# Matmuls on the identity ahead of TensorE's first work, and the first mask row written next to the split of x

## The chip, the cores and the metric

The kernel runs as one program on all eight cores of one Trainium2 chip. Each core computes two of the sixteen batches from load to store, and no core waits for another. The metric is device time in microseconds (us), taken on the slowest core; lower is better.

## The reference

Per batch there is an x (256 tokens by 512) and a context (256 by 512), and four attention layers follow each other on x:

```
layer 0: q, k, v = W x + b (x read as 256 channels by 512 positions), 16 heads of 16
         a = softmax(where(mask, q k^T * 0.25, -inf))
         x = instance_norm(x) * sqrt(relu(a (v*v) - (a v)^2)) + a v
layer 1: x = x + tanh(gate) * (attention(x Wq, layer_norm(ctx) Wk, Wv) Wo)
layer 2: attention with layer norms, then a gelu feed-forward of width 2048
layer 3: grouped attention with an additive mask, add, layer norm
```

The change touches only the start of layer 0. All arithmetic is in float32, and each product of a projection is made of three matmuls on a high and a low part.

## The kernel before, in words

**Units.** The work is cut into ten attention units. Layer 0 has four of them (unit 0 and 1 are the two halves of the heads of batch 0), each with 512 keys.

**The order.** Every engine walks over one list of operations and picks out its own. The list comes from a table: each operation has a due time, and `make_script` (L208) sorts by it. The times only set the order. What really starts an operation is its semaphores, and each engine's queue is strictly in order, SyncE's DMA queue too.

**The start of unit 0.** Loads of context, x, mask bytes and biases go out on SyncE, the three layer 0 weights on ScalarE's queue. ScalarE makes the high part of each weight third (`WS`), VectorE the low part (L1304), and VectorE splits the context (L1266, L1269) and x (L1295, L1298). TensorE then projects (`do_job`, L275): K and Q of unit 0 (six matmuls of 512 columns each), V of unit 0 (24 matmuls of 128 columns), and K and Q of unit 1.

K and Q go from PSUM to `natural` on ScalarE (L922, two activations), GpSimd makes the low part (L1348), SyncE stores both to `bounce` in HBM (L1539) and loads them back, rearranged, into `key_stack` (six DMAs, L1566) and `query_stack` (three, L1580). Right behind these, SyncE copies the mask row into partition 96 of `key_stack` (L1636). It has to wait until VectorE has written the row (`do_mask`, L1227), which in VectorE's order stands behind the evacuation of V into `values` (L1138) and the cast of the query mask (L1312).

**The first scores.** `stacks_ready` makes TensorE's first scores matmul (L619) wait for both stacks, for the mask row (`m_moved`) and for constants. The first ten scores then alternate with VectorE's maxima (L1076) over two PSUM banks; after them come the two row matmuls (L637), and then transposed scores (L658) beside scores, and the exponentials on ScalarE.

`identr_done` says that VectorE has written the identity `IDR` (L1272), its first instruction.

Of the kernel before, what the change touches and what calls it, by code (L numbers as in the profile page):

```python
# [12 lines left out]
P = 128  # L13
# [82 lines left out]
def value_jobs(u):  # L96
# [18 lines left out]


EVENTS = [
    (-86.235, "ctx_load", 0), (-85.789, "x", 0), (-85.69, "WL", "w0"), (-82.046, "WS", "w0", 1), (-71.092, "stacks", 0), (-67.434, "split_ctx", 0),
    (-67.23, "onehot", 0, 0), (-62.341, "mask_load", 0), (-57.449, "consts", 0), (-55.94, "WS", "w0", 0), (-54.947, "onehot", 0, 1),
    (-54.866, "split_x", 0), (-51.021, "onehot", 0, 2), (-48.943, "onehot", 0, 3), (-46.847, "norm_mask", 0), (-44.517, "J", 0, "K"),  # L120
    (-44.115, "J", 0, "Q"), (-43.836, "stacks", 1), (-39.838, "onehot", 1, 0), (-38.247, "ones", 1), (-35.036, "WS", "w0", 2), (-34.402, "J", 0, "V"),
    (-34.357, "norm0", 0), (-34.063, "stack", 0, "K"), (-29.723, "onehot", 1, 1), (-27.45, "onehot", 1, 2), (-19.268, "stack", 0, "Q"),
    (-18.63, "mask", 0), (-16.764, "J", 1, "K"), (-15.475, "onehot", 1, 3), (-12.464, "WL", "k1"), (-12.443, "J", 1, "Q"), (-9.049, "norm_sum", 0, 0),
    (-6.357, "norm_sum", 0, 1), (-4.875, "x", 1), (-4.177, "norm_sum", 0, 2), (4.146, "stack", 1, "Q"), (4.554, "stack", 1, "K"),
    (7.701, "ctx_load", 1), (8.761, "ones", 2), (15.634, "WL", "v1"), (18.475, "mask", 1), (20.946, "J", 1, "V"), (22.902, "WS", "k1", 1),
    (24.485, "split_ctx", 1), (24.561, "consts", 1), (25.421, "tanh"), (26.242, "norm_sum", 0, 3), (27.929, "ctx_load", 2), (28.624, "WS", "k1", 3),
# [153 lines left out]
def build(nc, A, out):  # L280
# [20 lines left out]
    for n, op in enumerate(script):  # L301
# [25 lines left out]
        elif kind == "J":  # L327
            _, u, job = op
# [42 lines left out]
    V = pl.new("values", [P, 2, 1024], F32)  # L371
# [221 lines left out]
    with nc.Block() as block:  # L593
        @block.tensor
        def _(pe):
# [204 lines left out]
            def do_proj(m, b):  # L800
# [10 lines left out]
                                         lambda _, h: w[:, h, 1, :], 1, start=m == 0, stop=m == HT - 1)  # L811
                last.then_inc(proj_done[b], 1)

            def stacks_ready(u, s):

                name = UNITS[u][0].name
                half = s // 2 if name in (1, 2) else 0
                for job in {0: ("K", "Q"), 3: ("K0", "Q0") if s == 0 else ("Q1",)}.get(name, (f"K{half}", f"Q{half}")):
                    pe.wait_ge(*stack_moves(u, job))
                if s:  # L820
                    return
                pe.wait_ge(m_moved[u % 2], mask_moves(u))
                if u < 2:
                    pe.wait_ge(stack_ones, u + 1)
                    pe.wait_ge(onehot_done, 4 * u + 4)
                    pe.wait_ge(consts_set, 1)
                    pe.wait_ge(identr_done, 1)
                if u in (4, 5):
                    pe.wait_ge(stack_ones, u - 1)
                if name == 3:  # L830
                    pe.wait_ge(mk_lo, u - 7)

            for op in script:
                if op[0] == "S":
                    do_scores(*op[1:])
                elif op[0] == "T":
                    do_scores_t(*op[1:])
                elif op[0] == "R":
                    do_rows(*op[1:])
                elif op[0] == "A":  # L840
                    do_attend(*op[1:])
                elif op[0] == "P":
                    do_job(*op[1:], 0)
                elif op[0] == "J":
                    do_job(*op[1:], 1 if ("P",) + op[1:] in at else None)
                elif op[0] == "fc":
                    do_fc(*op[1:])
                elif op[0] == "proj":
                    do_proj(*op[1:])
# [196 lines left out]
        def _(dve):  # L1046
# [226 lines left out]
            for op in script:  # L1273
# [27 lines left out]
                elif op[0] == "WS" and op[1] == "w0":  # L1301
# [1 line left out]
                    dve.wait_ge(w_hi, n + 1)  # L1303
                    dve.tensor_tensor(WA[:, LO, part], WA_RAW[:, LO, part], f32(WA[:, HI, part]),  # L1304
                                      ALU.subtract).then_inc(w0_lo, 1)
                elif op[0] == "mask":
                    do_mask(op[1])
                elif op[0] == "norm0" and op[1] % 2 == 0:
                    b = op[1] // 2
# [450 lines left out]
```

## Time and profile before

| | us |
|---|---|
| median of 3 runs | 641.96 (637.33 to 657.44) |
| time of the profiled execution | 637.76 |
| its span on the slowest core (core 2) | 635.7 |
| shortest span of a core (core 1) | 624.9 |
| TensorE busy on core 2 | 580.7 (91%) |
| VectorE, ScalarE, GpSimd busy | 384.4, 340.8, 294.4 |
| granted TensorE clock, mean of core 2 | 0.975 |

The span runs from the first to the last instruction of a core; the time of the execution has 2.1 us more than the longest span. The page of the profile shows one core, the slowest. The granted clock is a share of full speed: 1.00 is 2.4 GHz, 0.50 is 1.2 GHz. Before the first event of the clock in a core's record the profile prints 1.00, whatever the clock was; there the durations of the matmuls tell it. Busy times of matmuls overlap their neighbours a little, so the distance between two starts is the better measure of a matmul in a stream.

### The profile page before, as it was taken

How to read it: one execution, taken by the hardware profiler on the slowest of the kernel's cores; microseconds unless marked ns; L12 is line 12 of the kernel's file. 1: busy time of each engine (PE TensorE's matmuls, PEld its weight loads, DVE VectorE, ACT ScalarE, POOL GpSimd, SP SyncE). 2: the span in 40 equal slices, each digit the busy share in tenths (PEclk: the TensorE clock that was granted, in tenths of full speed). 3: DMA queues.
4: the chain of work that ended last, by engine and by line, in shares of the span. 5: the costliest groups of instructions: out<-in, count | busy, mean ns of one | idle time of the engine just before them, and what ended most of it. 6: DMA issues, size and time to landing. Idle time of an engine off the chain costs nothing.

```text
span 635.7 us, 12037 instructions; the slowest of 8 cores (624.9 to 635.7 us)
## 1 busy us (share of the span) xinstructions
PE 580.7 (91%) x4664; PEld 442.6 (70%) x4664; DVE 384.4 (60%) x806; ACT 340.8 (54%) x615; POOL 294.4 (46%) x269
## 2 busy tenths in 40 slices
PE   1769999999999998989997899999999899999995
PEld 1636656566577666778885676899999777777763
DVE  3256687776766464335376579844743356776775
ACT  3445567576776576646636647453442434544450
POOL 4630234347146116795413753555742133954462
PEclk9968999999999999999998999999999979999998
DMA  6692325217323524884657566242530611600001
GB/s 128 155 257 53 98 78 103 66 44 159 92 80 112 153 58 148 251 218 128 185 148 214 140 162 192 34 156 84 144 91 1 167 35 67 166 1 2 1 27 41
DMA packets 50712, 70.50 MB, mean 111 GB/s; under 512 B 6764, under 2 KB 21696, under 8 KB 50656
## 3 DMA queue, kind: packets, MB, share of 16 engines
q1 hardware_dynamic: 43504, 57.94, 35.2%
q10 hardware_dynamic: 7152, 11.80, 6.2%
q8 instruction: 37, 0.61, 0.4%
q14 instruction: 19, 0.16, 0.1%
HBM read 51.22 MB, written 16.25 MB: 106 GB/s over the span
## 4 chain that ended last, share of the span: by engine, by line
PE 69%; DMA 8%; POOL 6%; ACT 5%; DVE 4%; SPq 3%; issue 3%; DVEq 0%; ACTq 0%; POOLq 0%
PE jobs L275 16%; PE attended L690 15%; PE scores_t L658 8%; PE scores L619 8%; PE scores_t L275 7%; PE scores_t L653 5%; PE scores L275 3%; PE attended L275 3%; DMA weights_a_raw<-w_wq 3%; PE scores_t L637 2%; ACT probs L866 2%; DMA key_stack<-bounce 2%; SPq L1590 2%; DVE minus_max L1076 1%; DMA query_stack<-bounce 1%
## 5 line engine op out<-in xcount | busy, mean ns | idle before, releaser
L866 ACT ACTIVATE probs<-scores_t 128x512 f32<-128x512 f32 x256 | 146.4, 598 | 115.8 <-PE scores_t L658 110.3
L1076 DVE TENSOR_REDUCE minus_max<-scores 128x1 fp32r<-128x512 f32 (+1 forms) x192 | 125.6, 680 | 68.8 <-PE scores L619 68.4
L619 PE MATMUL scores<-key_stack,query_stack 97*128 97x512 f32 (+2 forms) x384 | 112.0, 352 | 12.2 <-issue 4.8
L658 PEld LDWEIGHTS scores_t<-query_stack,key_stack 101*128 101x128 f32 (+1 forms) x512 | 90.0, 192 | 35.5 <-ACT probs L866 14.5
L658 PE MATMUL scores_t<-query_stack,key_stack 101*128 101x256 f32 (+1 forms) x512 | 108.4, 297 | 4.7 <-ACT probs L866 3.8
L1085 DVE RECIPROCAL reciprocals<-attended 128x128 f32<-128x128 f32 x80 | 74.2, 941 | 40.1 <-PE attended L690 39.9
L619 PEld LDWEIGHTS scores<-key_stack,query_stack 97*128 97x128 f32 (+1 forms) x384 | 65.5, 194 | 34.2 <-DVE minus_max L1076 17.3
L690 PE MATMUL attended<-probs,values 128*32 128x256 f32 x1024 | 69.7, 390 | 3.3 <-ACT probs L866 3.0
L1066 DVE CUSTOM_DVE_ANT_0 scores<-scores,mask_clamped 128x256 f32<-128x256 f32 x128 | 51.6, 449 | 32.9 <-PE scores L619 32.4
L1348 POOL TENSOR_TENSOR natural<-natural 128x512 fp32r<-128x512 f32 (+1 forms) x28 | 35.1, 1255 | 62.6 <-ACT natural L922 46.0
L1363 POOL TENSOR_TENSOR probs_halved<-probs 128x512 f32<-128x512 f32 x32 | 41.0, 1285 | 26.9 <-PE attended L690 15.7
L886 ACT ACTIVATE query_stack<-scores_t 5x512 fp32r<-5x512 f32 (+2 forms) x48 | 35.2, 732 | 33.0 <-PE scores_t L637 32.3
L1524 POOL TENSOR_TENSOR ff_hidden_split<-ff_hidden_split_raw,ff_hidden_split 128x256 fp32r<-128x256 f32 x32 | 28.7, 905 | 50.9 <-DVE ff_hidden_split L1334 50.9
L690 PE MATMUL attended<-probs,ones 128*32 128x256 f32 x768 | 51.9, 388 | 0.0
L275 PEld LDWEIGHTS scores_t<-ff_x_split,ff_chunk 128*128 128x128 f32 x384 | 48.6, 191 | 2.1 <-POOL ff_x_split L1348 0.6
L275 PE MATMUL scores_t<-ff_x_split,ff_chunk 128*128 128x256 f32 x384 | 49.6, 283 | 0.2 <-POOL ff_x_split L1348 0.2
L690 PEld LDWEIGHTS attended<-probs,values 128*32 128x32 f32 x1024 | 27.1, 110 | 25.0 <-ACT probs L866 5.7
L653 PE MATMUL scores_t<-key_stack,ident_r 128*128 128x512 f32 x128 | 42.9, 416 | 0.7 <-ACT query_stack L886 0.5
L1329 DVE TENSOR_TENSOR ff_chunk<-ff_chunk_raw,ff_chunk 128x512 fp32r<-128x512 f32 x32 | 29.3, 939 | 22.1 <-ACT ff_chunk L990 22.0
L1001 ACT ACTIVATE ff_hidden_split_raw<-scores_t,fcb 128x256 f32<-128x256 f32 x32 | 15.2, 480 | 46.7 <-PE scores_t L275 46.7
L275 PE MATMUL jobs<-x_split,weights_a 128*128 128x256 f32 (+1 forms) x216 | 33.2, 304 | 1.9 <-DVE x_split L1298 1.4
L690 PEld LDWEIGHTS attended<-probs,ones 128*32 128x32 f32 x768 | 21.5, 110 | 16.9 <-issue 4.2
(183 smaller groups left out, 983.2 us busy)
## 6 DMA issues: line engine op xcount, KB each, us to landing
bounce<-natural SPq DMA_DIRECT2D x28, 512.0 KB, 3.7
query_stack<-bounce SPq DMA_DIRECT2D x48, 256.0 KB, 4.8
key_stack<-bounce SPq DMA_DIRECT2D x24, 256.0 KB, 5.3
ff_chunk_raw<-w_fc SPq DMA_DIRECT2D x16, 256.0 KB, 3.2
ff_chunk_raw<-w_proj SPq DMA_DIRECT2D x16, 256.0 KB, 3.5
key_stack<-bounce SPq DMA_DIRECT2D x24, 128.0 KB, 5.8
ctx_raw<-ctx SPq DMA_DIRECT2D x4, 512.0 KB, 5.7
weights_b_raw<-w_wk ACTq DMA_DIRECT2D x2, 1024.0 KB, 6.5
```

The source lines that it names most:

```text
L275: last = pe.matmul(out, lhs(k, a), rhs(k, b), start=start and k == 0 and n == 0, stop=stop and k == depth - 1 and n == 2)
L619: last = pe.matmul(SB[:, n % 2, i * layer.keys:(i + 1) * layer.keys], stack_q(u, depth, qt, q0 + i * P, P), keys, start=True, stop=True)
L653: pe.matmul(bank, IDR[:, :], mask_split(par)[:, h].rearrange("p k n -> p (k n)"), start=h == HI, stop=False)
L658: last = pe.matmul(bank[:, kk * TOK:(kk + 1) * TOK], KS[0:layer.depth, par, blk, (k % 2) * P:(k % 2 + 1) * P], stack_q(u, layer.depth, qt, ...
L690: last = pe.matmul(OB[32 * c:32 * c + 32, g % 2, (1 - part) * TOK:(2 - part) * TOK], lhs, rhs, start=s % layer.out_steps == 0 and kk == 0 ...
L866: act.activation(PR[:, steps[u, s] % 2, j, :], AB[:, v % 2, :], ACT.Exp, scale=layer.scale).then_inc(act_done, 1)
L886: act.activation(dst, src, ACT.Copy).then_inc(act_done, 1)
L1066: last = dve.tensor_tensor_reduce(out=o, in0=o, in1=mask_clamped(u % 2)[:, 0, i, :], scale=-1.0, scalar=3.0e38, op0=ALU.add, op1=ALU.min, ...
L1076: dve.tensor_reduce(dst, src, AX.X, ALU.max, negate=True).then_inc(maxima_done, 1)
L1085: dve.reciprocal(RC[:, cols], OB[:, g % 2, cols]).then_inc(recip_done, 1)
L1348: pool.tensor_tensor(d(LO), d(RAW), f32(d(HI)), ALU.subtract).then_inc(lo_done, 1)
L1363: last = pool.tensor_tensor(halved_probs(u)[:, c:c + 2, :], probs[:, c:c + 2, 0:TOK], probs[:, c:c + 2, TOK:2 * TOK], ALU.add)
```

## The change

VectorE writes the mask row of unit 0 right behind the split of x; the later rows stay where they are. TensorE gets three runs of matmuls on the identity: 72 ahead of everything, 12 behind Q of unit 0, and 16 behind Q of unit 1. Each multiplies the 128x128 identity by itself into the first 128 columns of a scores bank, which the first real scores overwrite; they wait only for the identity.

```diff
 EVENTS = [
+    (-87.235, "warm", 0, 72), (-86.235, "ctx_load", 0), ...
-    (-54.866, "split_x", 0), (-51.021, "onehot", 0, 2), ...
+    (-54.866, "split_x", 0), (-54.856, "mask_row", 0), (-51.021, "onehot", 0, 2), ...
-    (-44.115, "J", 0, "Q"), (-43.836, "stacks", 1), ...
+    (-44.115, "J", 0, "Q"), (-44.105, "warm", 1, 12), (-43.836, "stacks", 1), ...
-    (-12.443, "J", 1, "Q"), (-9.049, "norm_sum", 0, 0), ...
+    (-12.443, "J", 1, "Q"), (-10.63, "warm", 2, 16), (-9.049, "norm_sum", 0, 0), ...
...
+            def do_warm(n):
+
+                pe.wait_ge(identr_done, 1)
+                for _ in range(n):
+                    pe.matmul(SB[:, 0, 0:P], IDR[:, :], IDR[:, :], start=True, stop=True)
...
+                elif op[0] == "warm":
+                    do_warm(op[2])
...
-                elif op[0] == "mask":
+                elif op[0] == "mask_row" or op[0] == "mask" and op[1]:
                     do_mask(op[1])
```

TensorE's order from the start of the program, before (each row is a line of the kernel, its operation, out<-in, shape and count):

```order
L275 MATMUL jobs<-ctx_split,weights_a 128x512 x6
L275 MATMUL jobs<-x_split,weights_a 128x512 x6
L275 MATMUL jobs<-weights_a,ctx_split 128x128 x24
L275 MATMUL jobs<-ctx_split,weights_a 128x512 x6
L275 MATMUL jobs<-x_split,weights_a 128x512 x6
L619 MATMUL scores<-key_stack,query_stack 128x512 x9
```

and now:

```order
L819 MATMUL scores<-ident_r 128x128 x72
L276 MATMUL jobs<-ctx_split,weights_a 128x512 x6
L276 MATMUL jobs<-x_split,weights_a 128x512 x6
L819 MATMUL scores<-ident_r 128x128 x12
L276 MATMUL jobs<-weights_a,ctx_split 128x128 x24
L276 MATMUL jobs<-ctx_split,weights_a 128x512 x6
L276 MATMUL jobs<-x_split,weights_a 128x512 x6
L819 MATMUL scores<-ident_r 128x128 x16
L620 MATMUL scores<-key_stack,query_stack 128x512 x9
```

The three runs stand in TensorE's own queue: the projection of K now comes behind 72 matmuls, V behind 12 more, the first scores behind 16 more. Nothing else of TensorE moved.

VectorE's order at the same place, before:

```order
L1295 CAST x_split<-x 128x1024
L1298 TENSOR_TENSOR x_split<-x,x_split 128x1024
L1304 TENSOR_TENSOR weights_a<-weights_a_raw,weights_a 128x512
L1138 TENSOR_TENSOR values<-jobs,value_bias 128x8x16 x4
L1312 CAST query_mask<-query_mask_bytes 128x512
L1227 TENSOR_SCALAR mask_row<-mask_bytes 1x512
```

and now:

```order
L1304 CAST x_split<-x 128x1024
L1307 TENSOR_TENSOR x_split<-x,x_split 128x1024
L1236 TENSOR_SCALAR mask_row<-mask_bytes 1x512
L1313 TENSOR_TENSOR weights_a<-weights_a_raw,weights_a 128x512
L1147 TENSOR_TENSOR values<-jobs,value_bias 128x8x16 x4
L1321 CAST query_mask<-query_mask_bytes 128x512
```

The mask row moved ahead of three groups, so it no longer stands behind V. The orders of SyncE, ScalarE and GpSimd are as before.

## Rows read from the trace of the kernel before

**Rows 1.** Spans and clocks of all cores: the slowest.
```profile
core 2: 635.7 us, clock 0.975
```

**Rows 2.** Chain of waits of core 2, 0 to 60: start, us, what.
```profile
26.44 7.34 DMA query_stack<-bounce
33.78 3.20 issue
36.98 0.54 PE scores L619
```

**Rows 3.** Waits of SyncE's queue, core 2, 0 to 50.
```profile
SPq L1636 <- DVE mask_row L1227: 3.9, 1, 3.9
```

**Rows 4.** Timeline, core 2, 0 to 50: start, us, engine, line, operation [idle before].
```profile
1.70 0.52 DVE L1272 CAST ident_r<-ident 128x128 fp32r<-128x128 f32 x1 [1.70 <-POOL onehot L1421]
...
11.95 2.90 PE L275 MATMUL jobs<-ctx_split,weights_a 128*128 128x512 f32 x6 [11.95 <-DVE ctx_split L1269]
...
14.90 1.23 DVE L1298 TENSOR_TENSOR x_split<-x,x_split 128x1024 fp32r<-128x1024 f32 x1
...
16.52 1.26 ACT L922 ACTIVATE natural<-jobs,bk 128x512 fp32r<-128x512 f32 x2
17.87 1.28 POOL L1348 TENSOR_TENSOR natural<-natural 128x512 fp32r<-128x512 f32 x1 [10.20 <-ACT natural L922]
19.18 3.04 SPq L1539 DMA_DIRECT2D bounce<-natural  x2
...
22.33 3.12 SPq L1566 DMA_DIRECT2D key_stack<-bounce  x6
22.98 5.38 PE L275 MATMUL jobs<-weights_a,ctx_split 128*128 128x128 f32 x24 [3.81 <-DVE weights_a L1304]
...
28.16 2.65 PE L275 MATMUL jobs<-ctx_split,weights_a 128*128 128x512 f32 x6
...
29.65 1.15 DVE L1227 TENSOR_SCALAR mask_row<-mask_bytes 1x512 fp32r<-1x512 uint8 x1
...
30.65 1.56 PE L275 MATMUL jobs<-x_split,weights_a 128*128 128x512 f32 x6
...
30.83 0.75 SPq L1636 DMA_DIRECT2D key_stack<-mask_row  x1
```

**Rows 5.** Timeline of TensorE on core 3, 0 to 52.
```profile
9.58 2.90 PE L275 MATMUL jobs<-ctx_split,weights_a 128*128 128x512 f32 x6 [9.58 <-DVE ctx_split L1269]
12.27 1.75 PE L275 MATMUL jobs<-x_split,weights_a 128*128 128x512 f32 x6
```

**Rows 6.** Timeline of TensorE on core 4, 0 to 52.
```profile
19.53 5.38 PE L275 MATMUL jobs<-weights_a,ctx_split 128*128 128x128 f32 x24 [3.81 <-DVE weights_a L1304]
24.71 2.87 PE L275 MATMUL jobs<-ctx_split,weights_a 128*128 128x512 f32 x6
27.38 2.12 PE L275 MATMUL jobs<-x_split,weights_a 128*128 128x512 f32 x6
```

**Rows 7.** Timeline of TensorE on core 2, 60 to 110.
```profile
68.42 2.79 PE L275 MATMUL jobs<-weights_a,ctx_split 128*128 128x128 f32 x24
```

**Rows 8.** Stretches, core 2: busy of PE, PEld, DVE, ACT, POOL, granted clock, DMA.
```profile
37.00:43.00 6.00, 5.11 (x8) 1.97 (x8) 4.52 (x8) 0.00 (x0) 0.57 (x1) 0.52 0.80 226
43.00:51.00 8.00, 7.90 (x34) 6.11 (x38) 6.12 (x10) 4.17 (x7) 0.00 (x0) 0.51 1.04 195
```

**Rows 9.** Timeline, core 2: two of the first scores pairs and a maxima pair.
```profile
38.36 1.39 PE L619 MATMUL scores<-key_stack,query_stack 97*128 97x512 f32 x2 [0.43 <-DVE minus_max L1076]
...
39.19 1.29 DVE L1076 TENSOR_REDUCE minus_max<-scores 128x1 fp32r<-128x512 f32 x2 [0.29 <-PE scores L619]
...
39.94 1.40 PE L619 MATMUL scores<-key_stack,query_stack 97*128 97x512 f32 x2 [0.19 <-DVE minus_max L1076]
```

**Rows 10.** Chain of waits of core 5, 0 to 45.
```profile
25.80 6.41 DMA query_stack<-bounce
```

More of the change, by code:

```diff
@@ L117 @@
 EVENTS = [
[L118 to L125, printed above, removed]
@@ L126 @@
-    (24.485, "split_ctx", 1), (24.561, "consts", 1), (25.421, "tanh"), (26.242, "norm_sum", 0, 3), (27.929, "ctx_load", 2), (28.624, "WS", "k1", 3),
[6 rows of a table removed]
+    (-87.235, "warm", 0, 72), (-86.235, "ctx_load", 0), (-85.789, "x", 0), (-85.69, "WL", "w0"), (-82.046, "WS", "w0", 1), (-71.092, "stacks", 0),
+    (-67.434, "split_ctx", 0), (-67.23, "onehot", 0, 0), (-62.341, "mask_load", 0), (-57.449, "consts", 0), (-55.94, "WS", "w0", 0),
+    (-54.947, "onehot", 0, 1), (-54.866, "split_x", 0), (-54.856, "mask_row", 0), (-51.021, "onehot", 0, 2), (-48.943, "onehot", 0, 3),
@@ new lines @@
+    (-46.847, "norm_mask", 0), (-44.517, "J", 0, "K"), (-44.115, "J", 0, "Q"), (-44.105, "warm", 1, 12), (-43.836, "stacks", 1),
+    (-39.838, "onehot", 1, 0), (-38.247, "ones", 1), (-35.036, "WS", "w0", 2), (-34.402, "J", 0, "V"), (-34.357, "norm0", 0),
+    (-34.063, "stack", 0, "K"), (-29.723, "onehot", 1, 1), (-27.45, "onehot", 1, 2), (-19.268, "stack", 0, "Q"), (-18.63, "mask", 0),
+    (-16.764, "J", 1, "K"), (-15.475, "onehot", 1, 3), (-12.464, "WL", "k1"), (-12.443, "J", 1, "Q"), (-10.63, "warm", 2, 16),
@@ L133 @@
+    (-9.049, "norm_sum", 0, 0), (-6.357, "norm_sum", 0, 1), (-4.875, "x", 1), (-4.177, "norm_sum", 0, 2), (4.146, "stack", 1, "Q"),
+    (4.554, "stack", 1, "K"), (7.701, "ctx_load", 1), (8.761, "ones", 2), (15.634, "WL", "v1"), (18.475, "mask", 1), (20.946, "J", 1, "V"),
+    (22.902, "WS", "k1", 1), (24.485, "split_ctx", 1), (24.561, "consts", 1), (25.421, "tanh"), (26.242, "norm_sum", 0, 3), (27.929, "ctx_load", 2),
[6 rows of a table added]
     (90.936, "J", 4, "CT0"), (92.602, "norm_sum", 1, 1), (94.96, "WS", "q1", 2), (95.571, "norm_sum", 1, 2), (99.175, "norm_sum", 1, 3),
```

12 rows, old and new, of the table EVENTS are left out of this document.

## The prediction

> **What bounds the kernel now.** First the spans of the cores: core 2 is the slowest and sets the time [rows 1]; its span of 635.7 us with 2.06 us around it is the profiled 637.76. TensorE is busy for 91% of it, so a delay ahead of its first scores is paid once, at the end, unless something behind has slack for it. I count all of it.
>
> Then the chain of waits at the start. It runs through the loads of the query stack, which land at 33.78, and then shows 3.20 us in which TensorE waits for nothing that the chain names, until the first scores at 36.98 [rows 2]. What is missing is the mask row: SyncE waited 3.9 us for VectorE before it could issue that copy [rows 3], issued it at 30.83, 6.15 us before the first scores [rows 4], and the first scores wait for it. VectorE wrote the row only at 29.65, behind V [rows 4].
>
> Last the clock. TensorE's first score stretch runs at 0.50 to 0.52 from 37 to 51 [rows 8]. So the kernel has two losses here, a late mask row and a low clock, and the change aims at both. What I look for is what the identity matmuls do to the queue in which they stand.
>
> **The mask row.** VectorE ends the split of x at 16.13, and the row takes 1.15 us: ready at 17.3, before SyncE asks for it. VectorE's next work, the low part of the third weight, comes after 22 us, so this costs nothing there; the cover is gone only if the mask bytes land after 22, and they were asked for before 2 us. SyncE would then issue the copy 3.9 us earlier, at 26.9; with the same 6.15 us it lands at 33.1, before the query stack at 33.8. Alone this step moves the first scores from 36.98 to 33.8: **3.2 us won**. Bounds: 0 (the copy lands as late as before for the traffic) and 3.2, since the query stack is late next. I take 3.2.
>
> **The 72 identity matmuls.** They start when the identity is there, 1.70 + 0.52 = 2.2, say 2.3. Their price is the dispute. V has the same form, 128 columns and 128x128 weights for each matmul: 24 of them from 22.98 to 28.16, 0.216 us each [rows 4], and again 0.216 on core 4, from 19.53 to 24.71 [rows 6]. At the high level it is 2.79 / 24 = 0.116 [rows 7]. And V leaves the clock where it is: on core 4 the K behind it still takes 2.67 from start to start, 0.44 for each 512 columns, and only Q gets shorter (2.12) [rows 6]. Six 512-column matmuls right before Q did bring the high level on core 3: 2.90 for K, 1.75 for Q [rows 5]. So the rows say that a stream like V does not raise the clock in its 5.2 us, and a stream of 512 columns does in about 3. I take 0.216 for all 72: 15.5 us, until 17.8. Bounds: all at 0.116, until 10.7, hidden before K at 11.95; or 17.8. I take the upper end, since the nearest row, V, has exactly this form.
>
> The Trainium skill, "TensorE: Matmul & The Clock Gate", Back-to-back issue gap, gives about 81 ns for a sustained 128-column matmul with its weight load; by that the run would end near 8 us, an estimate, and would cost K nothing. The trace disagrees (216 and 116 ns); Weight-path perf modes of that page says that the fast weight load is not used for FP32.
>
> **What waits for K.** K was ready at 11.95 and now begins at 17.8, ends 2.9 later, 20.7. Its way on, from rows 4: ScalarE's evacuation to the store is 16.52 to 19.18, 2.7; from the store to the key stack's loads is 19.18 to 22.33, 3.15. That gives the store at 23.4 and the loads at 26.6, where they were at 22.33: 4.3 later. (ScalarE took K at 16.52 although K had ended at 14.85, so part of the 5.9 us by which K is late was slack.) From there to the last load of the query stack is 22.33 to 26.44 [rows 2, 4], 4.1: now 30.7. It landed 7.34 later [rows 2], on core 5 6.41 [rows 10]: 38.0, or 37.1. Q comes right behind K, ends by 23.4, is stored by 26.4 and is not last. The mask copy goes out behind the query stack, near 31.1, and lands at 37.3, under the stack's landing. So the first scores come at 38.0 instead of 36.98: the delay of 4.3 less the 3.2 won, **1.0 us lost**.
>
> **The 12 and the 16, and the clock.** V began 3.8 us after Q's end (16.27 + 2.90 to 22.98), by ScalarE's and VectorE's work on the third weight. With Q's end at 22.2 to 23.4 it begins at 26.0 to 27.2, and the 12 (2.6 or 1.4 us) lie in that gap: nothing. From V's start to Q of unit 1's end were 9.2 us (22.98 to 30.65 + 1.56); then come the 16, 1.9 at the high and 3.5 at the low level. TensorE is free at 26.6 + 9.2 + 1.9 = 37.7, just under 38.0: nothing, with bounds 0 and the third rival's price. If the clock is high when the scores begin, what is there to win? The pairs of scores are 1.58 apart, and VectorE needs 1.29 of that [rows 9]: at most 0.29 for each of five pairs, 1.5. From 43 to 51 TensorE is busy 7.90 and VectorE 6.12 [rows 8]: at most 1.9 more. But in the first stretch the alternation with VectorE leaves TensorE little to do, the low clock did not rise in its 6 us, and at the high level the matmuls would fill still less of it. I take **0.5 us won**, bounds 0 and 3.4.
>
> **Sum.** 637.76 + 1.0 - 0.5 = 638.3 on the profile's own scale. The slowest core stays one of the late ones: K now begins at 17.8 on all eight, so the early ones lose more, but core 1 had 10.8 us to spare. The median of the runs shown, 641.96, is 4.2 above the profiled execution, the fastest run 0.4 below it. A new median can fall anywhere there; I go by the middle of 637.33 and 641.96, 639.6, which is 1.9 above the profiled one: **640**.
>
> **Rivals**, on the profile's scale, with 1.9 added in brackets.
>
> *The clock follows the identity run.* If it rose as under K on core 3, after some 2.7 us, the run would be 12 at 0.216 and 60 at 0.116, and end at 11.9: K is not late. ScalarE took K at 16.52 for its own reasons, so the store and key stack stay as they are, and the whole gain is the mask row's 3.2 and 0 to 3.4 for the scores: 631.2 to 634.6, centre 633 (635). For it: V is only 5.2 us long, and 72 are three times that. Against it: V raised it on neither core 2 nor core 4 [rows 4, 6]. The Trainium skill stands on this side: in What you observe, on the same TensorE page, a run of sixty-four 128-column bf16 matmuls drops from 107 to 56 ns each on its way. No run here has shown that yet. Chance 0.2.
>
> *The late start, but warm scores.* The first scores come at 38.0 directly behind the 16 and keep the high level: 1.0 - 3.4 = 2.4 won, 635.4 (637). For it: no idle time is left before them. Against it: the alternation. Chance 0.1.
>
> *TensorE's queue holds the scores.* V, K, Q and the 16 stand in one queue ahead of the first scores. At the low level throughout they take 5.18 + 2.67 + 2.9 + 3.5 = 14.2 from 27.2 on: 41.4, where the stacks landed at 38.0. It decides from the point where that sum passes 38.0. Then the first scores are 4.4 late: 642.2 (644). For it: a gap of 2 to 3 us before V in which the clock can fall, and V does not raise it. Against it: K and Q of unit 1 got faster on cores 2 and 4 [rows 4, 6]. It is the side on which the change makes the kernel slower. Chance 0.2.
>
> **Numbers.** The forecast, 634.5 to 641 on the profile's scale, has 0.5; the rivals 0.2, 0.1 and 0.2. The range, 633.5 to 645 in measured medians, takes in the centre of the first rival and the third, and leaves out the far end of the first and a median above all of these. About 2% (12.8 us) is what a measurement of this kernel can tell from no change; none of the cases is that large: same 0.95, faster 0.03, slower 0.02.
>
> **What would show it.** Right: 72 matmuls from 2.3 to about 17.8, 0.216 apart; K beginning at 17.8 on all cores; the key stack's loads at 26.6; the mask copy right behind the query stack's loads, with no wait of SyncE for VectorE; first scores near 38 on all cores alike. Wrong: the run ending before 12, or the starts of its matmuls falling to 0.12 apart; first scores before 35; scores pairs 1.3 apart with the clock at 1.00 after them. The forecast also fails if the landing of the stacks, now asked for by eight cores at one moment, is much longer than 7.3.

## The result and the profile after

The changed kernel takes 642.29 us (median of 20 executions, 639.45 to 702.17), the kernel before 638.66 beside it (635.90 to 700.24). The ratio is 1.0065, interval 1.0045 to 1.0085: **4.2 us slower**, with bounds of 2.9 and 5.4. That is below the 2% at which a verdict is given, and well outside the uncertainty of the comparison. I had forecast 0.5 us slower on the profile's scale and a median of 640.0. In some executions of either kernel the cores of a die run at a lower clock and the time is some per cent longer; medians and extremes above take them in, while ratios and mean spans use the others alone, called undisturbed below.

The spans of the cores, against 635.7 on core 2 and 624.9 on core 1 before [rows 1]:

```profile
core 1: 632.7 us, clock 0.975
core 2: 632.6 us, clock 0.977
core 3: 646.6 us, clock 0.956
core 7: 629.2 us, clock 0.979
```

Core 3, which had 626.0 before, is now the longest by far; core 1 is 7.8 longer and core 2 shorter than before. Here is the start of core 3 (timeline: start, us, engine, line, operation):

```profile
2.27 15.62 PE L819 MATMUL scores<-ident_r 128*128 128x128 f32 x72 [2.27 <-DVE ident_r L1281]
12.93 0.42 DVE L1236 TENSOR_SCALAR mask_row<-mask_bytes 1x512 fp32r<-1x512 uint8 x1
17.70 2.79 PE L276 MATMUL jobs<-ctx_split,weights_a 128*128 128x512 f32 x6
...
21.70 1.45 PE L819 MATMUL scores<-ident_r 128*128 128x128 f32 x12
25.67 4.13 PE L276 MATMUL jobs<-weights_a,ctx_split 128*128 128x128 f32 x24 [2.52 <-DVE weights_a L1313]
26.40 2.67 SPq L1575 DMA_DIRECT2D key_stack<-bounce  x6
...
30.58 0.77 SPq L1645 DMA_DIRECT2D key_stack<-mask_row  x1
...
34.41 1.90 PE L819 MATMUL scores<-ident_r 128*128 128x128 f32 x16
38.02 0.70 PE L620 MATMUL scores<-key_stack,query_stack 97*128 97x512 f32 x2 [1.71 <-DMA query_stack<-bounce]
```

Set beside [rows 4, 5]: the 72 are there, 0.21 apart from the second to the last on all eight cores (V has 0.216), and the clock stays low through all of them; K begins at 17.7 on all eight; the mask row is written before K is even projected, and its copy goes out right behind the query stack. SyncE's queue has no wait for VectorE in this stretch any more (3.9 us in [rows 3]). It waits for GpSimd, that is for K and Q, as it did before, and longer: 25.7 us where core 3 had 18.2.

```profile
SPq L1548 <- POOL natural L1357: 25.7, 4, 19.1
```

The chain of waits of core 3 now begins with the identity run and leaves 0.4 us between the landing of the query stack (37.64) and the scores (38.02), where [rows 2] had 3.20:

```profile
2.27 15.62 PE scores L819 x72
17.90 2.60 PE jobs L276 x6
...
23.25 3.07 DMA bounce<-natural
...
30.05 7.59 DMA query_stack<-bounce
```

So the steps at the start went much as I had priced them. What differs is how many cores they went so for. First scores by core:

| core | 0 | 1 | 2 | 3 | 4 | 5 | 6 | 7 | mean |
|---|---|---|---|---|---|---|---|---|---|
| before | 36.47 | 33.10 | 36.98 | 33.49 | 32.52 | 35.75 | 33.80 | 35.82 | 34.74 |
| changed | 38.67 | 38.59 | 38.41 | 38.02 | 37.79 | 38.98 | 38.22 | 37.51 | 38.27 |

The four cores that were late (0, 2, 5, 7) lost 2.1 us, the four early ones 4.9, all together **3.5 us in the mean**, close to what the time lost.

### The profile page after: what moved, and what is told of

The parts are those of the page before. It is cut to its first block, busy times and chain, and to the rows that moved or that the text cites. A ratio compares the mean times of both kernels' runs of the same rounds, so it can differ in the third digit from the quotient of the medians.

```text
span 646.6 us, 12237 instructions; the slowest of 8 cores (629.2 to 646.6 us)
## 1 busy us (share of the span) xinstructions
PE 605.6 (94%) x4764; PEld 467.7 (72%) x4764; DVE 384.4 (59%) x806; ACT 340.7 (53%) x615; POOL 294.5 (46%) x269
## 4 chain that ended last, share of the span: by engine, by line
PE 73%; DMA 6%; ACT 6%; POOL 5%; DVE 3%; issue 3%; SPq 2%; DVEq 0%; POOLq 0%; ACTq 0%
PE jobs L276 17%; PE attended L691 14%; PE scores_t L659 9%; PE scores L620 9%; PE scores_t L276 7%; PE scores_t L654 5%; PE scores L276 3%; PE attended L276 3%; PE scores L819 2%; ACT probs L875 2%; PE scores_t L638 2%; DMA weights_a_raw<-w_wq 2%; DMA key_stack<-bounce 1%; DVE minus_max L1085 1%; DMA mask_bytes<-key_mask 1%
## 5 line engine op out<-in xcount | busy, mean ns | idle before, releaser
L620 PE MATMUL scores<-key_stack,query_stack 97*128 97x512 f32 (+2 forms) x384 | 113.5, 356 | 9.0 <-DVE minus_max L1085 4.4
L659 PEld LDWEIGHTS scores_t<-query_stack,key_stack 101*128 101x128 f32 (+1 forms) x512 | 91.9, 197 | 37.7 <-ACT probs L875 14.2
L659 PE MATMUL scores_t<-query_stack,key_stack 101*128 101x256 f32 (+1 forms) x512 | 111.1, 303 | 6.0 <-ACT probs L875 3.3
L620 PEld LDWEIGHTS scores<-key_stack,query_stack 97*128 97x128 f32 (+1 forms) x384 | 66.9, 199 | 30.9 <-DVE minus_max L1085 17.7
L1075 DVE CUSTOM_DVE_ANT_0 scores<-scores,mask_clamped 128x256 f32<-128x256 f32 x128 | 51.6, 449 | 32.7 <-PE scores L620 32.0
L1338 DVE TENSOR_TENSOR ff_chunk<-ff_chunk_raw,ff_chunk 128x512 fp32r<-128x512 f32 x32 | 27.5, 884 | 22.7 <-ACT ff_chunk L999 22.7
L276 PE MATMUL jobs<-x_split,weights_a 128*128 128x256 f32 (+1 forms) x216 | 34.5, 313 | 0.3 <-POOL x_split L1357 0.3
```

What stands on the lines that cost most here:

```text
L276: last = pe.matmul(out, lhs(k, a), rhs(k, b), start=start and k == 0 and n == 0, stop=stop and k == depth - 1 and n == 2)
L620: last = pe.matmul(SB[:, n % 2, i * layer.keys:(i + 1) * layer.keys], stack_q(u, depth, qt, q0 + i * P, P), keys, start=True, stop=True)
L659: last = pe.matmul(bank[:, kk * TOK:(kk + 1) * TOK], KS[0:layer.depth, par, blk, (k % 2) * P:(k % 2 + 1) * P], stack_q(u, layer.depth, qt, ...
L1075: last = dve.tensor_tensor_reduce(out=o, in0=o, in1=mask_clamped(u % 2)[:, 0, i, :], scale=-1.0, scalar=3.0e38, op0=ALU.add, op1=ALU.min, ...
```

## Is any core the slowest? What all executions say

The prediction had dismissed the early cores: "core 1 had 10.8 us to spare". Every execution reports the span and clock of each core, so this can be read without a new kernel. Over the 88 undisturbed executions of the kernel before that ran beside the experiments, core 0 to core 7 were the longest in 7, 14, 10, 18, 8, 11, 10 and 10 of them. The means of the cores lie between 630.8 and 633.2; one core varies from execution to execution by 4.0 (standard deviation). Core 1, with 624.9 in the profile, has 633.1 in the mean and was the longest in 14. Its 10.8 us were for the most part the luck of one execution.

The kernels' profiled executions, 14 of them with 8 cores each, show where the luck comes from. I fitted the span of these 112 cores to two numbers: when the first scores start, and for how many us the clock is low between 55 and 620 us (a stretch at a share in between the two levels counts by its share).

span = 585.8 + 1.11 x first scores + 0.51 x low clock; left over 2.1 us (the spans themselves vary by 5.2).

A late start is paid in full, whatever core it is (1.11, uncertain by 0.13; 1.3, uncertain by 0.35, when only cores of one kernel are compared with each other). The low clock later is paid by half, as the two levels of 2.4 and 1.2 GHz would have it, and it has nothing to do with the start (correlation -0.005). The low clock lay between 3.4 and 34 us; core 3 had 34.1 of it after the change, which is what its 646.6 is made of, and core 2 had 13.7 before. So the longest of eight is a draw from eight similar cores plus the start that all share, and what moves the time is the mean of the starts.

## The experiments

Each ratio is to the kernel before, run beside it. Two measures stand beside the ratio below: the mean over the cores of the first scores in the profiled execution, and the mean of the eight spans over all undisturbed executions, which is steadier than the longest span. "Added" counts matmuls added to TensorE's program.

| kernel | added | ratio to before (95%) | first scores | mean span |
|---|---|---|---|---|
| before | 0 | 1 | 34.7 | 632.0 |
| the change | 100 | 1.0065 (1.0045 to 1.0085) | 38.3 | 634.9 |
| mask row alone | 0 | 0.9976 (0.9950 to 1.0001) | 32.7 | 630.2 |
| 72 alone | 72 | 1.0146 (1.0105 to 1.0187) | 40.0 | 640.6 |
| without the 72 | 28 | 1.0023 (0.9996 to 1.0050) | 32.0 | 632.2 |
| 18 wide for the 72 | 46 | 1.0033 (1.0007 to 1.0059) | 32.0 | 633.1 |
| mask row, 28 small | 28 | 1.0023 (0.9992 to 1.0054) | 32.3 | 631.9 |
| the change, 72 small | 100 | 0.9994 (0.9963 to 1.0024) | 33.0 | 630.0 |
| the change, mask row late | 100 | 1.0106 (1.0067 to 1.0144) | 39.9 | 638.0 |
| fill behind scores, wide run ahead | 100 | 0.9956 (0.9928 to 0.9984) | 33.2 | 628.2 |
| 41 of the 72 whole | 100 | 0.9999 (0.9971 to 1.0028) | 32.8 | 631.3 |
| fill behind scores alone | 100 | 0.9945 (0.9918 to 0.9973) | 31.8 | 628.3 |
| mask row, 100 small | 100 | 0.9968 (0.9934 to 1.0002) | 31.7 | 630.5 |
| mask row, 156 small | 156 | 1.0021 (0.9992 to 1.0049) | 32.0 | 632.4 |

The experiments ran in three groups, after the runs of the change itself. The kernel before had a mean span of 631.7 beside the first four, 631.7 beside the next four, and 632.6 beside the last four; its 632.0 in the table is the mean of all. A mean span is uncertain by 0.7 to 1.4 against it, so differences under 1 us between two rows are not to be read.

**The mask row alone.** The three runs are taken out of the table of events:

```diff
-    (-87.235, "warm", 0, 72),
-    (-44.105, "warm", 1, 12),
-    (-10.63, "warm", 2, 16),
```

> The early mask row alone, no identity matmuls. Theory A (the step priced in the prediction, counted on every core): K and V stay where they were before, SyncE issues the mask copy right behind the query stack's loads, and the first scores come with the landing of the query stack, about 30 to 34 us, mean of the eight cores near 32 where it was 34.7; time 2.5 to 3.2 us below the kernel before. Rival B (the copy lands as late as before whatever its issue, or the gain is eaten by slack behind): no change within 1 us.

The first scores came 2.0 us earlier in the mean, and the time fell by 1.5, less than the 2.5 to 3.2 expected; the interval of the ratio just takes in no change, the mean span is 1.5 shorter, uncertain by 0.8. The step was priced at 3.2 on core 2. In the kernel before, the first scores come 1.9 to 3.8 us after the query stack has landed, 2.8 in the mean of the cores.

**The 72 alone.** The mask row back in its old place, the 12 and the 16 out:

```diff
-    (-54.856, "mask_row", 0),
-    (-44.105, "warm", 1, 12),
-    (-10.63, "warm", 2, 16),
```

> The run of 72 alone, mask row late as before, no 12 and no 16. Theory A (the time follows the mean of the first scores over all eight cores, since any of them can be the slowest): K at 17.7 on all, V near 26, mask row near 32, first scores near 39 on all cores, 4 to 4.5 us above the former mean of 34.7; time 4 to 5 us above before. Theory of the prediction (only the cores that were late before count): 2 us above before. Rival C (the loss comes later in the kernel from something else of the change): no change or under 1 us.

It cost 9.3 us, twice the 4 to 5 expected and more than the 5.3 us by which the first scores moved. SyncE waits for the mask row again, since the row stands behind a V that has itself become late (waits of SyncE's queue, core 3):

```profile
SPq L1647 <- DVE mask_row L1238: 1.4, 1, 1.4
```

The other 4 us are not explained by the start. I come to them below.

**Without the 72.** The same as the change but for the first run:

```diff
-    (-87.235, "warm", 0, 72),
```

> The change without the run of 72, so mask row early, 12 and 16 kept. Theory A: the 12 lie in a gap before V, the 16 end before the stacks land, so the time is that of the early mask row alone, 2.5 to 3.2 us below before, and 6 to 7 us below the whole change. Rival C: if the 12 and 16 or the mask row carry the loss, it stays as slow as the whole change, 4 us above before.

The start did what was expected, 32.0 in the mean, and the time did not: 1.5 us above before (0.3 below to 3.2 above) instead of 2.5 to 3.2 below. Something behind the start had taken time back. With the 4 us of the 72 alone, this was a miss of my new theory.

**18 wide matmuls for the 72.** Each has 512 columns, so the run has the columns of the 72 in a quarter of the instructions, and it ends before K on every core:

```diff
-    (-87.235, "warm", 0, 72),
+    (-87.235, "warm", 0, 18),
...
+                    if at_ in (0,):
+                        pe.matmul(OB[:, 0, :], IDR[:, :], IDR[:, :].unsqueeze(1).to_broadcast([P, 4, P]), start=True, stop=True)
```

> The run of 72 matmuls of 128 columns is made 18 of 512 columns (the same 9216 columns, the identity read four times over), 12 and 16 as in the change, mask row early. Theory A (the 128-column run is paced by its weight loads and keeps the clock low, a wide run raises it): 18 take 0.43 us each at the low level, the clock rises in the run, it ends by 10 us, K and Q run at the high level (1.5 us each); first scores as in the early mask row alone, time 2.5 to 3.5 us below before. Rival D (any run of matmuls ahead raises the clock no more than the 72 did): K still takes 2.9, and the run ends at 10.0.

This run does raise the clock, where the 72 did not (TensorE, core 3):

```profile
2.27 7.10 PE L820 MATMUL attended<-ident_r 128*128 128x512 f32 x18 [2.27 <-DVE ident_r L1284]
9.58 1.63 PE L276 MATMUL jobs<-ctx_split,weights_a 128*128 128x512 f32 x6 [0.20 <-issue]
...
18.40 5.38 PE L276 MATMUL jobs<-weights_a,ctx_split 128*128 128x128 f32 x24 [2.87 <-DVE weights_a L1316]
```

K takes 1.63 instead of 2.90 [rows 5] there. On cores 2 and 5 K begins at 12.29 and 12.15, 2.9 and 4.1 us behind the run; the granted clock has fallen again by then, at 11.6 and 12.1, and K takes 2.90. On core 3 V is back at the low level after two gaps, and over the cores the first scores, at 32.0, are no earlier than without it: behind K and Q the way goes through ScalarE, GpSimd and two DMAs, and 1.3 us of TensorE is hidden there. And again the time was worse than the start.

**28 small matmuls.** Here no work is added, only instructions: behind Q of unit 0 stand 28 matmuls of 8 columns, and nothing else is added but the early mask row.

```diff
-    (-87.235, "warm", 0, 72),
-    (-44.105, "warm", 1, 12),
-    (-10.63, "warm", 2, 16),
+    (-44.105, "warm", 1, 28),
...
+                    elif at_ in (1,):
+                        pe.matmul(SB[0:8, 0, 0:8], IDR[:, 0:8], IDR[:, 0:8], start=True, stop=True)
```

> Early mask row, and 28 matmuls of 8 columns by 8 weights columns behind Q of unit 0, where TensorE idles: as many instructions as the 12 and the 16, next to no work. Theory F (the count of TensorE's instructions sets where its next block of program is fetched; with 28 more the fetch falls beside the last gather of the moments near 96 us, which lands 2.7 us after its issue instead of 2.0, TensorE idles 1.0 to 1.5 us before the row matmuls of unit 2 instead of 0.5, and on some cores the clock falls there): landing 2.6 or more, from V of unit 1 to V of unit 2 (units counted from 1) 40 to 41 us on most cores instead of 38.3, time about 2 us above the early mask row alone. Rival G (the idle comes from the 12 and 16 as work, or from the earlier start): gap 0.5 us and time as with the mask row alone.

The loss is there again: 1.0023 against 0.9976 for the mask row alone, and 1.8 us in the mean span. So it belongs to the instructions added, not to the work or the clock at the start. What it is stands in the section on the hardware.

**The change with 72 small ones.** The number of instructions is that of the change; the first run ends at 4.3 instead of 17.8:

```diff
+                    elif at_ in (0,):
+                        pe.matmul(SB[0:8, 0, 0:8], IDR[:, 0:8], IDR[:, 0:8], start=True, stop=True)
```

> The change with the 72 at the front made 8 columns wide: the same 100 added matmuls and instruction count, the run over by about 6 us. Theory A: K is no longer late, first scores mean near 32 instead of 38.3. Theory F: the fetch falls where it did in the change, so the gather lands 2.0 us after issue, no clock fall near 105. Together the time is 4 to 6 us below the whole change, 1.5 to 3 us below the kernel before. Against F: if it is as slow as the change without the 72 (0.2% above before), the count of instructions doesn't matter.

This is the clean measure of the 72, with the number of instructions held: first scores 5.2 us later, mean span 4.9 us longer, ratio 1.0065 against 0.9994. The whole loss of the change is the time that K waits. Against the kernel before, the 1.5 to 3 us expected did not come: the ratio is no different from 1, the mean span 1.7 shorter, and the first scores were at 33.0, not 32.

**The change with the mask row late.**

```diff
-    (-54.856, "mask_row", 0),
```

> The whole change but for the mask row, which stays behind V. First scores wait for V at 26, its evacuation and the copy: 39.5 to 41.5, 1.7 us behind the change; same instruction count as the change, so theory F has no clock fall near 110. Time 1.5 to 2.5 us above the change, about 1.0% above before, and 3 us below the 72 alone. Rival: as slow as the 72 alone (1.5% above), then the loss there is the late mask row and not the fetch.

The first scores came 1.6 us later than in the change, the time is 2.6 us longer (1.0106 against 1.0065), 3.1 in the mean span. So the early row is worth its 2 us also inside the change. Against the 72 alone, which starts equally late (39.9 and 40.0), this kernel is 2.6 us shorter, although it has 28 matmuls more.

**A fill behind the scores.** What the change wanted, a high clock in the scores, can be had in the gaps themselves. Behind each of the first ten scores matmuls stands one 512-column matmul on the identity, into a bank that the first product with the values will overwrite; ten such stand ahead of the first scores, 80 small ones at the front.

```diff
                 last.then_inc(scores_ready, 1)
+                if n < 10:
+                    do_warm(9, 1)
```

> Early mask row, 80 tiny matmuls ahead (8 columns), ten 512-column matmuls behind Q of unit 1 and one 512-column matmul behind each of the first ten scores: 100 added matmuls in all. If TensorE kept busy between the scores holds the clock high from the first score on, scores pairs are 1.3 to 1.4 apart instead of 1.58, and the stretch from first score to first attended matmul takes 10.5 us instead of 13: 4 to 6 us below before. If the ten wide ones come too late or the clock falls anyway, 1.5 to 3 us below before, as the early mask row alone.

From the first scores to the first product with the values it is 10.4 us, where it is 13.2 before and 12.8 in the change. The kernel is faster than both: 0.9956, that is 2.8 us. The stretch is as short as expected, the gain is less than the 4 to 6 us expected; its first scores were at 33.2, 0.5 behind those of the mask row alone.

**41 of the 72 whole.** The other 31 are small, so K may begin at 12.0 on every core:

```diff
-                for _ in range(n):
-                    pe.matmul(SB[:, 0, 0:P], IDR[:, :], IDR[:, :], start=True, stop=True)
+                for i_ in range(n):
+                    if at_ == 0 and i_ >= 41:
+                        pe.matmul(SB[0:8, 0, 0:8], IDR[:, 0:8], IDR[:, 0:8], start=True, stop=True)
...
```

> The change, but of the 72 matmuls at the front only the first 41 are whole; the other 31 multiply 8 columns. The number of instructions is that of the change and of the run with 72 small ones (0.9994), so only the time at which K may start differs: by 2.27 + 41 x 0.216 + 31 x 0.03 = 12.1 us on every core. With 72 small ones K began at 9.6 to 12.4 us, 11.1 in the mean. Theory A (the mean over the cores counts, since any core can be the slowest): K is 1.0 us later in the mean, the first scores some 0.5 to 1 later than 33.0, mean span 0.5 to 1 above 630.0, ratio 1.000 to 1.001. The prediction's theory (only the late cores count): K does not move on the cores that began at 12, so ratio and the longest span are those of the 72 small ones. If instead half of the 72 costs half of what all cost, 2.3 us, the ratio is 1.003, and neither holds.

K began at 11.95 on all cores, and the first scores were not later at all (32.8 against 33.0), since Q waits for the split of x and ScalarE for its other work. Ratio 0.9999. The mean span is 1.4 below the kernel before beside it, where the 72 small ones had 1.7 below theirs: no difference. The first scores that were to come later did not, so this run does not tell the two theories apart; the 88 executions and the fit above do. It does say that the price of the run sits in its last 31 matmuls.

**The fill alone.** The ten wide ones ahead of the scores are gone:

```diff
-    (-87.235, "warm", 0, 80),
+    (-87.235, "warm", 0, 90),
-    (-10.63, "warm", 2, 10),
```

> Mask row early, 90 matmuls of 8 columns at the front (until 4.9 us, ahead of every K), no run behind Q, and one 512-column matmul behind each of the first ten scores; 100 added instructions as in the change. Against the run with fill (0.9956) only the ten wide matmuls ahead of the first scores are gone. Theory H (the fill holds the high clock where it already is high; the wide ones bring it there): without them the first scores start at the low level on most cores, the ten scores and ten fills at 0.44 take about 9 us until the clock rises, and from first score to the first product with the values it is 12 to 13 us: ratio 0.998. Theory I (TensorE busy without a break raises the clock by itself, whatever came before): 10.4 to 11.5 us, ratio 0.995 to 0.997.

From first scores to first product 10.5 to 12.2 us, 11.1 in the mean, with 13.0 in the kernel with 100 small ones and no fill; ratio 0.9945, as good as with the wide run. Theory H had the first scores begin at the low level on most cores. They did so on three only, 4, 5 and 7: Q of unit 1 had raised the clock on all cores, and there it had been lost again by the first scores. It was back after 3.4, 6.8 and 3.4 us of the low level, and the stretch took 11.4, 12.2 and 11.3 us. This is TensorE of core 4:

```profile
31.90 0.75 PE L619 MATMUL scores<-key_stack,query_stack 97*128 97x512 f32 x1 [2.37 <-DMA query_stack<-bounce]
32.45 0.63 PE L821 MATMUL attended<-ident_r 128*128 128x512 f32 x1
32.87 0.63 PE L619 MATMUL scores<-key_stack,query_stack 97*128 97x512 f32 x1
33.30 0.63 PE L821 MATMUL attended<-ident_r 128*128 128x512 f32 x1
...
35.40 0.40 PE L619 MATMUL scores<-key_stack,query_stack 97*128 97x512 f32 x1
35.64 0.40 PE L821 MATMUL attended<-ident_r 128*128 128x512 f32 x1
35.99 0.50 PE L619 MATMUL scores<-key_stack,query_stack 97*128 97x512 f32 x1
36.33 0.40 PE L821 MATMUL attended<-ident_r 128*128 128x512 f32 x1
36.59 0.50 PE L619 MATMUL scores<-key_stack,query_stack 97*128 97x512 f32 x1
```

At 32.45 a fill and a scores matmul take 0.85 from start to start, at 35.99 a pair takes only 0.60, and there VectorE's maxima, 0.66 each, set the pace. On cores 1, 3 and 6 the clock never fell; on 0 and 2 it fell for 3.4 us and came back. In the kernel before it is low for 13.7 us from about the first scores on, on all eight cores. That it rises in the fill speaks for theory I; that 11.1 is more than the 10.4 of the kernel with the wide run, which is high throughout, is what H had right. In the changed kernel, without fill, the clock is high when the scores begin on core 0 and the first three pairs are 1.3 apart; at 43.3 it is lost, for 6.8 us (on the other cores between 0.2 us before the first scores and 4.5 behind them, for up to 13.7):

```profile
36.93 1.90 PE L819 MATMUL scores<-ident_r 128*128 128x128 f32 x16
38.67 0.68 PE L620 MATMUL scores<-key_stack,query_stack 97*128 97x512 f32 x2
39.96 1.10 PE L620 MATMUL scores<-key_stack,query_stack 97*128 97x512 f32 x2 [0.62 <-DVE minus_max L1085]
41.25 1.10 PE L620 MATMUL scores<-key_stack,query_stack 97*128 97x512 f32 x2 [0.18 <-DVE minus_max L1085]
...
47.49 0.63 PE L620 MATMUL scores<-key_stack,query_stack 97*128 97x512 f32 x1
```

This is the best version that I ran, 3.5 us faster than before; in mean span it is 4.3 below the kernel before, where the change is 2.9 above.

**100 small ones, and 156.** Both have the early mask row and one run of small matmuls at the front that ends before K everywhere.

```diff
+    (-87.235, "warm", 0, 100),
```

> Mask row early and 100 matmuls of 8 columns at the front (until 5.2 us, ahead of every K); nothing else. Work as in the run with the mask row alone (0.9976), number of instructions as in the change. Theory F (what an added run costs behind its own time is where its number of instructions puts TensorE's next fetch of program): with 100 the last gather of the moments at 96 us is undisturbed, steps from the third V to the fourth 38.2 to 38.5 us on nearly all cores, ratio 0.997 to 0.999, as with 0. Rival (every added instruction costs something): 28 cost 1.0023 against 0.9976, so 100 cost more, over 1.004.

```diff
+    (-87.235, "warm", 0, 156),
```

> Mask row early and 156 matmuls of 8 columns at the front (until some 6.8 us, ahead of every K); nothing else. 156 is 28 more than 128; a matmul with its load of weights is two instructions, so 128 of them fill one block of program if an instruction takes 64 bytes of the 16 KB that a fetch moves. Theory F with that period: the fetches fall where 28 put them, at 95.5 us: the moments land late, the gap before the row matmuls is 1.0 to 2.0 us, the step from the third V to the fourth 40 to 42 us on most cores, ratio 1.001 to 1.003. If the period is another, the step is 38.3 and the ratio 0.998. Rival (every added instruction costs something): the ratio is above that of 100 small ones in both cases.

100 added instructions cost nothing (0.9968, with 0.9976 for none); 156 came to 1.0021, as 28 had, 1.9 us more than 100 in the mean span (uncertain by 1.1). The rival, a price for each instruction, is out.

## Why the prediction was wrong

- **The step that failed is the one from one core to the kernel**: "the slowest core stays one of the late ones ... core 1 had 10.8 us to spare". I priced the delay of 4.3 and the gain of 3.2 on core 2 of one execution and took 1.0 as the kernel's. Core 2 itself did what I had said (36.98 to 38.41). But any core can be the slowest, the early ones are delayed by 4.9, and the term is 3.5, not 1.0; the time moved by 4.2. The rows that would have told me stood in my own groups: K at 9.58 and 11.95 on two cores [rows 4, 5], from the same instructions. K's start on core 3 was 9.58 before and 11.85, 11.44, 12.42 and 12.16 in four of the experiments, 9.58 again in a fifth. It belongs more to the execution than to the core: over the ten kernels in which nothing holds K up, every core has a K before 9.7 and one behind 11.1.
- **The 72 at 0.216 until 17.8**: right, on all cores (0.21 apart, K at 17.70). The first rival, a clock that follows the run, fell: in 15.6 us of this stream it never rose. "TensorE: Matmul & The Clock Gate" of the Trainium skill, What you observe, has a run of sixty-four 128-column bf16 matmuls speed up on its way; the trace disagrees for this form, 128 columns in FP32, with 0.21 us from the second to the last of 72. The 18 wide ones raised it within 7.1.
- **K to the first scores** (loads at 26.6, first scores at 38.0): right in size, 26.3 and 38.27 in the mean. The last load of the query stack landed after 7.6 on core 3 and 6.6 to 8.4 over the cores, with 6.4 to 7.6 before: half a us more in the mean.
- **The mask row, 3.2 won**: the mechanism is right, the copy goes out without a wait for VectorE; the size is that of core 2 (3.20 in [rows 2]) and too large for the kernel. By the runs it is 2.0 us of start and 1.5 us of time alone, 1.6 and 2.6 within the change. The row itself took 0.42 us there and not 1.15, which changed nothing.
- **The 12 and the 16 at nothing**: right as far as can be told; with them the mean span was 1.7 below the kernel before (72 small ones), without them 2.2 below (100 small ones), which is no clear difference. The third rival, TensorE's queue holding the scores, came true by half: on cores 0 and 6 the first scores stand directly behind the 16, but at 38.67 and 38.22, since Q of unit 1 ran at the high level in part.
- **0.5 won by the clock**: right in size. First scores to first product took 13.2 and now 12.8. The high level is lost behind the third pair on core 0, and sooner on the others.
- **From profile to median, 1.9**: too large by one. Twenty executions of the kernel before have a median 0.9 above the profiled one; three, one of them at 657.44, had put it at 4.2. That error hid part of the miss: 640.0 was forecast and 642.29 came, but the change itself was 0.5 forecast and 4.2 measured. Set against the 641.96 of the three runs shown, 640.0 even lay on the faster side.

The whole then adds up in mean spans, each against the kernel before beside it: the early mask row -1.5 alone and -2.2 with 100 small ones, with the 12 and the 16 and 72 small ones -1.7, and the 72 made whole +4.9 (630.0 to 634.9). The change is then 2.9 above the 632.0 of all groups, by the ratio of the times 4.2.

## What to carry to other kernels

A term that differs between cores is priced by its mean over the cores, unless many executions show that one core is always last; one execution's longest core is a draw. Work put in front of a queue to warm the clock must end before its first real instruction can start; here 18 matmuls of 512 columns raised the clock and 72 of 128 columns did not, and what helped the time was to put the work into the gaps in which the clock is lost. And when instructions are taken out of an engine's program to test a part of a change, put as many harmless ones in their place.

## What the runs showed of the hardware

**Where the program's own fetches fall matters.** The profile lists a DMA queue for instructions. In the page of the changed kernel (the kernel before has 37, 0.61):

```profile
q8 instruction: 38, 0.62, 0.4%
```

38 packets with 0.62 MB make 16 KB each. Between 88 and 98 us, later where the start is late, the kernel gathers the moments by eight DMAs of 32 KB; GpSimd's squares start when the last has landed, ScalarE works on what they give before its next exponentials, and TensorE waits for these. In the kernel with 156 small ones one such packet falls into the flight of the last gather, in the kernel with 100 it doesn't (DMA of core 4, 92.3 to 95.3 and 93.0 to 96.0: queue, packets, MB, share; then the issues, KB, median us to landing). A packet of 8 KB on another queue, q14, passes there in every kernel, on all cores:

```profile
q8 instruction: 1, 0.02, 1.9%
q14 instruction: 1, 0.01, 1.1%
...
moments<-moments_raw SPq DMA_DIRECT2D x2, 32.0 KB, 2.6
```

```profile
q14 instruction: 1, 0.01, 1.1%
...
moments<-moments_raw SPq DMA_DIRECT2D x2, 32.0 KB, 2.0
```

On all 24 cores of the kernels with 28 and 156 added matmuls the 16 KB packet is there and the median of the last two gathers is 2.5 to 3.1 us (the last alone 2.3 to 3.6); on all 72 cores of the nine kernels with 0 or 100 it isn't, and the median is 1.9 to 2.1. What follows from it, with 156 and then with 100 (timeline, core 7 and core 4):

```profile
96.77 1.04 POOL L1404 TENSOR_TENSOR mean_squares<-moments 128x512 f32<-128x512 f32 x1 [5.64 <-issue]
...
99.23 2.79 PE L275 MATMUL jobs<-weights_a,ctx_split 128*128 128x128 f32 x24
...
103.73 0.60 PE L637 MATMUL scores_t<-ident_r,minus_max 128*101 128x128 f32 x2 [1.42 <-ACT probs L879]
```

```profile
95.86 1.04 POOL L1404 TENSOR_TENSOR mean_squares<-moments 128x512 f32<-128x512 f32 x1 [4.75 <-issue]
...
99.20 2.79 PE L275 MATMUL jobs<-weights_a,ctx_split 128*128 128x128 f32 x24
...
102.84 0.39 PE L637 MATMUL scores_t<-ident_r,minus_max 128*101 128x128 f32 x2 [0.56 <-ACT probs L879]
```

GpSimd starts 0.9 us later against TensorE's V, TensorE stands idle for 1.42 instead of 0.56, and on this core the row matmuls behind the gap take 0.60 instead of 0.39: the granted clock has fallen, at 103.6, for 6.8 us. From this V to the next it is then 42.0 us, instead of 38.3. Over the cores of the kernels with 28 or 156 that step is 38.6 to 42.3; with 0 or 100 it is 38.2 to 38.5 on all but four of 72.

With 46 and with 72 added matmuls the packet falls among the earlier gathers, on all 16 cores; the slowest of these lands in 2.6 to 3.3, and SyncE needs longer to issue the eight (72 alone, core 6; the kernel before needs 5.30 for the same eight there):

```profile
100.71 6.16 SPq L1601 DMA_DIRECT2D moments<-moments_raw  x8
```

The step is then 40.3 to 42.2 on 15 of 16 cores. Over all 14 kernels the two cases do not overlap: on the 42 cores on which the packet passes while the eight gathers are in flight, TensorE stands idle for 0.85 to 2.02 us before the row matmuls, and the clock falls before the next V on 31 of them; on the other 70 it is 0.41 to 0.67, and the clock falls on 2. That is what the forecasts for the 72 alone, without the 72 and with 18 wide ones had left out, some 2 to 3 us. The two cleanest pairs, in mean span: 630.2 with none added against 631.9 with 28 small ones, 630.5 with 100 against 632.4 with 156. The changed kernel, with 100, is on the lucky side: there the packet starts 1.5 to 2.2 us ahead of the first gather on 54 of 56 cores.

That 156 acts as 28 does was forecast from a period of 128. A matmul instruction has 64 bytes by the Trainium skill, "TensorE: Matmul & The Clock Gate", Step-by-step; if its load of weights has as many, 128 pairs make 16 KB. The trace agrees, by the size of a packet, by one packet more with 100 added (38 against 37), and by the kernels with 28 and 156.

**Open.** Why the gathers are slower while the packet passes was not tried. With 100 added the luck does not hold on every core: on core 7 of the kernel with 100 small ones the packet falls, at 94.5, among the first gathers (two of them land in 2.5 and 2.6, SyncE takes 5.81 us for its eight issues), and the step is 41.8; it does so too on core 1 of the change with 72 small ones, with a step of 38.8. On two more cores the step is 39.8 and 39.9 without a packet; the clock fell there behind an idle time like that of the others. And nothing here tells what sets the low clock after 200 us, which differs from 3 to 34 us between the 112 cores and is the larger part of what makes one core slower than another of the same kernel.
